# Filter temporaries stored channel by channel, a re-split prologue, and re-ordered work on both sides of the MLP stage

## The edit

`vsb` and `csb` hold a filter unit as channel, frequency, part (before: frequency, part, channel), with the bias copied to the same order (`b2cols`), so that the last subtraction writes runs of eight adjacent elements; the first addition now reads PSUM in strides. The prologue loads in batches of 4, 8, 8, 8 and 4 tiles, normalises 15 tiles on GpSimd, 15 on ScalarE and 2 on VectorE, builds the spectral weights after the first batch, and leaves all residual additions to after the normalisation: 12 tiles on GpSimd, 20 on VectorE with the temporary and the gain in PSUM. In step 0 ScalarE alone evicts `dft_w`. At the start of the MLP stage the first pair's inverse DFT is done for 24 of 32 channel groups inside `idft_h`, ScalarE evicts the last groups, and the weight split moves ahead. At the end of the stage GpSimd normalises the last tiles ahead of their scalings and additions. The second layer's spectral weights are built during `dft_w` instead of after the MLP stage.

```diff
 RS = PAIRS + LAG
-PRO_ACT = (7, 6, 6, 3)
+BATCH = (4, 8, 8, 8, 4)
...
 EVEN = KWS + 1
 PB = 8
...
+R_DVE = 20
+PARTS = 12
 EARLY = 13
+SOON = 24
+V_DVE = SOON // 2 + 2
+V_ACT = CGROUPS - V_DVE
...
+ROW0_BATCH = 2
+Z_DVE0 = TILES - sum(PRO_ACT) - sum(PRO_POOL)
...
-        vsb = at("vsb", [P, 2, GROUP, 2, HALF], o); o += size(vsb.shape)
-        csb = at("csb", [P, 2, GROUP, 2, HALF], o); o += size(csb.shape)
+        vsb = at("vsb", [P, 2, HALF, GROUP, 2], o); o += size(vsb.shape)
+        csb = at("csb", [P, 2, HALF, GROUP, 2], o); o += size(csb.shape)
...
+
+            def first_pair(s, a, b):
+
+                if a == 0:
+                    pe.wait_ge(h2_done, TILES * s)
+                for cg in (b - 2, b - 1):
+                    turned(s, cg)
+                t = slice(GROUP // 2 * a, GROUP // 2 * b)
+                for bank, m, h0 in ((6, DE, 0), (7, DO, H - ROWS)):
+                    dst = ps[:, bank - (2 if a else 0), 0:ROWS * GROUP * (b - a)]
+                    mm = pe.matmul(dst, m, v_of(s)[:, t, h0:h0 + ROWS, :], start=True, stop=True)
+                mm.then_inc(iw_soon if a == 0 else iw_mm, 1)
+
             def idft_h(s):
...
                     mm.then_inc(ih_mm, 1)
+                    if cg == SOON + 1:
...
                     mm.then_inc(f2_mm, 1)
 
             def mlp(s):
-                pe.wait_ge(h2_done, TILES * s)
-                for half in range(2):
-                    for v in (v_act, v_dve):
-                        pe.wait_ge(v, CGROUPS // 2 * s + CGROUPS // 4 * (half + 1))
-                    t = slice(HALF // 2 * half, HALF // 2 * half + HALF // 2)
-                    for bank, m, h0 in ((6, DE, 0), (7, DO, H - ROWS)):
-                        dst = ps[:, bank, TOK // 2 * half:TOK // 2 * half + TOK // 2]
-                        mm = pe.matmul(dst, m, v_of(s)[:, t, h0:h0 + ROWS, :], start=(half == 0), stop=True,
-                                       skip_group_check=True)
...
 
             pe.wait_ge(cst_in, 16)
             for s in range(len(STEPS)):
-                if s % IMAGES == 0:
+                if s == 0:
+                    dc_bias(0)
+                dft_w(s)
+                if s and s % IMAGES == 0:
                     dc_bias(s // IMAGES)
...
                 batch(BATCHES - 1, last=True)
                 act.wait_ge(y_done, (UNITS + 1) * (s + 1))
-                with act.Fori(0, CGROUPS // 4) as j:
+                with act.Fori(0, SOON // 4) as j:
                     for r in (0, 2):
                         v_out_(s, 4 * j + r, r)
+                for cg in (SOON, SOON + 2, *range(SOON + 4, CGROUPS)):
+                    v_out_(s, cg, cg % 4)
...
             dve.nop().then_inc(x_out, X_CREDIT)
-            build_spectral(0)
-            for b in range(TILES // PB):
-                dve.wait_ge(x_in[b], 16)
-                if b == TILES // PB // 2:
+            for b in range(len(BATCH)):
+                dve.wait_ge(x_in[b], 16 * (1 + (b == ROW0_BATCH)))
+                if b == ROW0_BATCH:
                     dve.wait_ge(row0_in, 16)
-                h0 = PB * ROWS * b
-                own_rows = slice(h0, h0 + PB * ROWS)
-                for t in range(PB):
-                    h = h0 + ROWS * t
+                t0 = sum(BATCH[:b])
+                own_rows = slice(ROWS * t0, ROWS * (t0 + BATCH[b]))
+                for t in range(t0, t0 + BATCH[b]):
+                    h = ROWS * t
                     own.add(bn(first, h, pst[:, h:h + ROWS, :]))
                 own.settle()
-                inverse_std(dve, own, pst[:, own_rows, 2], pva[:, :], prs[:, own_rows], pn0[:, :])
-                own.add(dve.scalar_tensor_tensor(pnm[:, own_rows], pst[:, own_rows, 1], -1.0, prs[:, own_rows],
-                                                 ALU.mult, ALU.mult))
-                own.settle()
-                dve.nop().then_inc(st_pro, 1)
-                for t in range(PB - PRO_ACT[b]):
+                n = ROWS * BATCH[b]
+                inverse_std(dve, own, pst[:, own_rows, 2], pva[:, 0:n], prs[:, own_rows], pn0[:, 0:n])
+                dve.scalar_tensor_tensor(pnm[:, own_rows], pst[:, own_rows, 1], -1.0, prs[:, own_rows],
+                                         ALU.mult, ALU.mult).then_inc(st_pro, 1)
+                if b == 0:
+                    build_spectral(0)
+                if b == 1:
+                    scale_spectral(0)
+                for t in range(t0 + PRO_POOL[b], t0 + BATCH[b] - PRO_ACT[b]):
                     for i in range(ROWS):
-                        h = h0 + ROWS * t + i
+                        h = ROWS * t + i
...
                 if t == R_POOL0:
                     dve.wait_ge(gain_in, 16)
+                    own.add(dve.tensor_copy(ps[:, 7, C:2 * C], gain1[:, :]))
                     dve.wait_ge(z_dve, Z_DVE0)
                     dve.wait_ge(z_act, sum(PRO_ACT))
+                    dve.wait_ge(z_pool, sum(PRO_POOL))
+                    own.settle()
                 else:
                     dve.wait_ge(r_dve, t - R_POOL0)
                 h = slice(ROWS * t, ROWS * t + ROWS)
-                own.add(dve.tensor_tensor(by_row(gz0[:, :, :]), ztile(0, ROWS * t), gains(gain1[:, :]), ALU.mult))
+                tmp = ps[:, 6].rearrange("p (h c) -> p h c", h=ROWS)
+                own.add(dve.tensor_tensor(by_row(tmp), ztile(0, ROWS * t), gains(ps[:, 7, C:2 * C]), ALU.mult))
                 own.settle()
-                dve.tensor_tensor(first[:, h, :], first[:, h, :], gz0[:, :, :], ALU.add).then_inc(r_dve, 1)
+                dve.tensor_tensor(first[:, h, :], first[:, h, :], tmp, ALU.add).then_inc(r_dve, 1)
 
             def combine(s, n, q, kws=GROUP):
...
 
                 dve.wait_ge(m2_mm, UNITS * s + n + 1)
-                bias = b2rep[:, q].rearrange("p r c -> p (r c)").unsqueeze(1).to_broadcast([P, kws, P])
-                v = vsb[:, q].rearrange("p j r c -> p j (r c)")[:, 0:kws]
-                cl = csb[:, q].rearrange("p j r c -> p j (r c)")[:, 0:kws]
-                src = ps[:, 4 + q, 0:P * kws].rearrange("p (j k) -> p j k", j=kws)
+                bias = b2cols[:, q].unsqueeze(2).to_broadcast([P, HALF, kws, 2])
+                v, cl = vsb[:, q, :, 0:kws], csb[:, q, :, 0:kws]
+                src = ps[:, 4 + q, 0:P * kws].rearrange("p (j r c) -> p c j r", j=kws, r=2)
                 dve.tensor_tensor(v, src, bias, ALU.add).then_inc(v_out, 1)
                 dve.wait_ge(v_out, UNITS * s + n + 1)
                 own.add(dve.tensor_scalar(cl, v, -LAM, LAM, ALU.max, ALU.min))
                 own.settle()
-                v, cl = vsb[:, q], csb[:, q]
                 if kws == 1 or isinstance(b, int) and b == 0:
-                    edge = yedge[:, 0 if kws > 1 else 1, :, :, q]
-                    ins = dve.tensor_tensor(edge, v[:, 0], cl[:, 0], ALU.subtract)
+                    edge = yedge[:, 0 if kws > 1 else 1, :, :, q].rearrange("p r c -> p c r")
+                    ins = dve.tensor_tensor(edge, v[:, :, 0], cl[:, :, 0], ALU.subtract)
                     if kws == 1:
                         ins.then_inc(y_done, 1)
                         return
                     own.add(ins)
-                    dst, v, cl = y_of(s)[:, q, :, 2:2 * GROUP], v[:, 1:], cl[:, 1:]
+                    dst, v, cl = y_of(s)[:, q, :, 2:2 * GROUP], v[:, :, 1:], cl[:, :, 1:]
                 else:
                     dst = y_of(s)[:, q, :, bass.ds(2 * GROUP * b, 2 * GROUP)]
-                dst = dst.rearrange("p c k -> p k c")
-                v, cl = (t.rearrange("p j r c -> p (j r) c") for t in (v, cl))
+                v, cl = (t.rearrange("p c j r -> p c (j r)") for t in (v, cl))
                 dve.tensor_tensor(dst, v, cl, ALU.subtract).then_inc(y_done, 1)
 
...
                     dve.wait_ge(x_out, X_CREDIT + TILES * s)
-                for q in range(2):
-                    if s == 0:
-                        for j in range(CGROUPS // 8):
-                            for r in (1, 3):
-                                a_out(s, q, j, r)
-                            residual(R_POOL0 + q * CGROUPS // 8 + j)
-                    else:
+                if s == 0:
+                    for t in range(R_POOL0, TILES):
+                        residual(t)
+                elif s % IMAGES:
+                    for q in range(2):
                         with dve.Fori(0, CGROUPS // 8) as j:
                             for r in (1, 3):
                                 a_out(s, q, j, r)
+                else:
+                    dve.wait_ge(spec_in, SPEC_IN * (s // IMAGES + 1))
+                    for cg in range(1, CGROUPS, 2):
+                        a_out(s, 2 * cg // CGROUPS, cg % (CGROUPS // 2) // 4, cg % 4)
+                        if cg // 2 < PARTS:
...
                 dve.wait_ge(y_done, (UNITS + 1) * (s + 1))
-                with dve.Fori(0, CGROUPS // 4) as j:
+                with dve.Fori(0, SOON // 4) as j:
                     for r in (1, 3):
```

(224 more changed lines are left out.)

19 lines of the change are left out of this document (10 added, 9 removed).

## The computation

```python
def layer(x):
    h = layer_norm(x, n1_g, n1_b)
    xf = rfft2(h, axes=(1, 2), norm='ortho')          # H x (W/2+1) x C, complex
    # eight blocks of 16 channels, complex 16 x 16 weights:
    o1 = relu(xf * w1 + b1)                           # relu on real and imaginary part
    o2 = softshrink(o1 * w2 + b2, 0.01)
    h = irfft2(o2, s=(H, W), axes=(1, 2), norm='ortho') + h   # h: the normalised input
    h = h + x
    r = h
    h = gelu(layer_norm(h, n2_g, n2_b) @ mw1 + mb1)   # 128 -> 512
    return h @ mw2 + mb2 + r                          # 512 -> 128
```

## Baseline

| | |
|---|---|
| median of three runs | 1789.91 us (1786.05 to 1791.61) |
| the profiled execution, its own time / its span | 1787.48 / 1785.7 us |
| busy: TensorE / VectorE / ScalarE / GpSimd | 92% / 67% / 52% / 35% |
| mean granted TensorE clock | 0.977 |
| prologue, up to the first `dft_w` | 0 to 91.9 us |
| first `dft_w`, 91.9 to 124 us | TensorE busy 32.0, GpSimd 0.0 us |
| filter of step 1, 546.6 to 649.0 us | TensorE busy 99.3, VectorE 87.8 us |
| start of the MLP stage of step 1, 678 to 700 us | TensorE busy 15.7 us at clock 0.77 |
| end of the MLP stage of step 0, 490 to 514 us | TensorE busy 19.6, GpSimd 21.4 us |
| first vector operation of `shrink` (L942), 128 x 512 | 685 ns |
| last vector operation of `shrink` (L959), 128 x 512 | 1044 ns over all its forms |

### Profiler output for the unedited kernel

How to read it: one execution, slowest core, us unless ns; L and a number is a source line. 1 busy time by engine, 2 the same in 40 slices (tenths; PEclk the granted TensorE clock), 3 DMA queues, 4 the chain that set the end, 5 groups by cost and what they waited for, 6 DMA issues and landing times.

```text
span 1785.7 us, 35087 instructions
## 1 busy us (share of the span) xinstructions
PE 1636.1 (92%) x11184; PEld 1453.6 (81%) x11184; DVE 1195.5 (67%) x2880; ACT 934.6 (52%) x1778; POOL 630.5 (35%) x756
## 2 busy tenths in 40 slices
PE   0099989999999998999999998999999999899999
PEld 0088878888889887888889887888888988688888
DVE  7959956666646976666664895666664697566663
ACT  4335426666634534666652452666663453466665
POOL 4800004777750001677781000477775000111111
PEclk9999989999998998999998999999999999999999
DMA  8210061333320033333330006133332003211111
GB/s 246 100 54 1 1 220 59 101 105 105 100 80 1 1 115 117 103 103 106 106 101 24 1 1 220 54 97 103 106 107 84 1 1 126 77 36 31 34 36 48
DMA packets 164896, 138.85 MB, mean 78 GB/s; under 512 B 9186, under 2 KB 127332, under 8 KB 164804
## 3 DMA queue, kind: packets, MB, share of 16 engines
q1 hardware_dynamic: 164516, 137.15, 24.0%
q10 hardware_dynamic: 288, 0.46, 0.1%
HBM read 70.47 MB, written 67.11 MB: 77 GB/s over the span
## 4 chain that ended last, share of the span: by engine, by line
PE 44%; DVE 21%; POOL 17%; issue 15%; ACT 1%; DVEq 1%; DMA 1%; SPq 0%; POOLq 0%; ACTq 0%
PE ps L641 13%; PE ps L496 7%; PE ps L590 6%; POOL arena L1191 6%; POOL gz L1160 4%; DVE vsb L942 4%; POOL gz L1164 4%; PE ps L632 4%; PE ps L634 3%; PE ps L633 3%; DVE csb L944 3%; DVE usb L931 3%; DVE usb L932 2%; POOL arena L1198 2%; PE ps L621 2%
## 5 line engine op out<-in xcount | busy, mean ns | idle before, releaser
L641 PEld LDWEIGHTS ps<-mw,gel 128*128 128x128 f32 x4096 | 533.2, 191 | 43.3
L641 PE MATMUL ps<-mw,gel 128*128 128x128 f32 x4096 | 536.4, 274 | 0.0
L751 ACT ACTIVATE gel<-ps,mb1f 128x512 f32<-128x512 f32 x512 | 351.6, 687 | 269.9 <-PE ps L634 238.7
L1198 POOL TENSOR_TENSOR arena<-arena,mb2rep 128x512 f32<-128x512 f32 x128 | 163.5, 1277 | 886.0 <-ACT hn L737 886.0
L632 PE MATMUL ps<-hth,mw1h 128*128 128x512 f32 x512 | 262.9, 513 | 8.1 <-DVE htl L1024 7.8
L1191 POOL TENSOR_SCALAR arena<-xnext,rstd,shift 128x128 f32<-128x128 f32 x384 | 168.4, 457 | 217.7 <-DVE shift L1127 217.7
L737 ACT ACTIVATE hn<-arena,shift,rstd 128x128 f32 (+1 forms) x512 | 221.6, 482 | 35.6 <-DVE shift L1127 35.6
L1007 DVE TENSOR_TENSOR arena<-ps,arena 128x512 f32 (+1 forms) x64 | 44.2, 691 | 266.0 <-PE ps L613 241.9
L496 PE MATMUL ps<-cst,arena 128*128 128x128 f32 x1024 | 130.2, 294 | 90.3 <-DVE arena L904 81.4
L634 PE MATMUL ps<-hth,mw1l 128*128 128x512 f32 x512 | 204.4, 399 | 0.0
L496 PEld LDWEIGHTS ps<-cst,arena 128*128 128x128 f32 x1024 | 129.4, 208 | 90.8 <-DVE arena L904 81.5
(11 more groups left out here) (92 smaller groups left out, 2428.8 us busy)
## 6 DMA issues: line engine op xcount, KB each, us to landing
arena<-aside SPq DMA_DIRECT2D x128, 256.0 KB, 5.0
aside<-gz SPq DMA_DIRECT2D x96, 256.0 KB, 3.0
between<-xout SPq DMA_DIRECT2D x62, 256.0 KB, 2.3
xnext<-between SPq DMA_DIRECT2D x62, 256.0 KB, 3.0
out_dram<-xout SPq DMA_DIRECT2D x62, 256.0 KB, 2.3
aside<-first SPq DMA_DIRECT2D x32, 256.0 KB, 2.0
xnext<-in_x_dram SPq DMA_DIRECT2D x31, 256.0 KB, 3.0
mw1raw<-in_L_mw_dram SPq DMA_DIRECT2D x4, 256.0 KB, 2.5
```

What stands on the lines that cost most here:

```text
L641: mm = pe.matmul(ps[:, r % 2, P * i:P * i + P], gel[:, r % 2, m, P * i:P * i + P], mw2[:, m, :], start=(m == 0 and i == 0), stop=(m == CHU ...
L751: act.activation(gel[:, r % 2, m, :], ps[:, 2 + m % 2], ACT.Gelu, bias=mb1f[:, m:m + 1]).then_inc(gelu_out, 1)
L1198: pool.tensor_tensor(t, t, b, ALU.add).then_inc(mb2_done, 1)
```

## Measured

The kernel now needs 5.0% less time.

The changed kernel takes 1699.08 us (median of four runs, 1697.59 to 1700.74); the kernel before took 1788.14 us beside it. The ratio is 0.950, 95% interval 0.948 to 0.952: 89 us faster. The forecast was 1722 us, range 1700 to 1745.

The account below looks back on a forecast made before the run. The prediction took four places as bounded differently: VectorE then TensorE in the filter, VectorE in the prologue, waits at the MLP stage's start and end. Gains of 19, 26, 12 and 11 us sum to 68, giving 1722 us, range 1700 to 1745.

Parts of the forecast that it names:

- Prologue: Before the first DFT: no GpSimd additions beside VectorE's small operations and 2 instead of 10 tiles normalised there; net 26 us.
- its 63 us: Prologue: estimated start of the first DFT, instead of 92 us, without the slowed VectorE operations and with fewer tiles there.
- The delay of 3 us: Before the first filter: charged because 12 tiles of about 2.6 us on GpSimd fill the first DFT's 32 us.
- Filter: VectorE's last subtraction falls from 1.06 to 0.69 us; TensorE then bounds; 0.13 us over 34 units and four steps, about 19 us.
- the 2.70 us: Filter: time per unit at which TensorE, busy 99.3 of 102.4 us, was to bound once VectorE fell to about 2.5 us.
- Start of the MLP stage: Waits for first sums and normalised rows: a quarter-size first pair and earlier split save about 3 us a step, 12 in all.
- End of the MLP stage: TensorE's two 4.4 us waits for GpSimd's normalisation go, and the late weight build too; 11 us.
- The late weight build: End of the MLP stage: its removal was counted within the 11 us gain, with no size of its own.
- The strongest counter-case: Filter: strided PSUM reads double the first addition to 1.4 us, VectorE bounds at 3.2 us, near 1800 us; slower given 0.02.

## Looking back

### Why the direction was right and the size too small

The main cause of the 89 us is the prologue: the first DFT along the width starts 36.85 us earlier, and only 0.4 us of that is lost in the DFT itself. The filter (27 us) and the end of the MLP stage (about 18 us) follow. The forecast put 26 us on the prologue, 19 on the filter, 12 on the start and 11 on the end of the MLP stage, 68 in all; the profiles show 36.4, 27.0, 4.6 and 18.4 us, 86.8 in all before rounding.

*Prologue: forecast a first DFT at 63 us and 3 us of delay behind it, 26 us net; measured 55.05 us and no wait at the filter.* The mechanism was right. In the kernel before, GpSimd added residuals in operations of 1.25 to 1.32 us while VectorE normalised, and VectorE's operations beside them took 1.14 to 1.18 us instead of 0.19. Holding GpSimd's additions back, with nothing else changed, started the first DFT at 57.0 instead of 91.9 us. The Trainium skill ("SBUF — State Buffer", section "Who interferes with whom") says that a VectorE instruction with two SBUF inputs, or in a two-port mode, and a GpSimd instruction that reads SBUF exclude each other for a whole instruction; the trace agrees, with VectorE stretched to about the length of one GpSimd addition.

The failed step is the size of this term: 26 us were counted, and 36.4 came. The forecast gave no sum for its 63 us, and it was too late even for the old split of the rows, which reached 57.0 us once GpSimd's additions were held back. Adding up mean durations of single instructions would overshoot by about as much: a statistics instruction has a mean of 0.415 us, but they overlap, and 16 of them stand in 5.38 us, 0.34 us apart. Over 64 of them that is 5 us, and the 24 small products of the weight build (means of 0.31 and 0.23 us, 0.16 us apart in the kernel before) make 3 more. That the 63 us came about in this way is not shown. The delay of 3 us did not come because the additions fitted beside the DFT, which ended at 87.5 us: GpSimd's 12 tiles ended at 86.4 us, and VectorE's 20 at 84.2 us, as its operations, with one operand in PSUM, kept 0.69 to 0.70 us each even beside GpSimd. That this shift was needed, and not only the early start, two runs show: with 24 of the 32 additions left on GpSimd, the kernel before gained nothing from the early start (1785.1 against 1782.8 us, 34.7 us of waiting at the first filter), and the changed kernel took 1731.1 instead of 1699.1 us.

*Filter: forecast 2.83 to 2.70 us a unit, 19 us; measured 2.83 to 2.65 us, and 27 us over four filters.* (0.13 us over 34 units and four steps is 17.7 us, not 19.) The bound was named rightly: VectorE's last subtraction fell from 1.06 to 0.69 us, and TensorE bounds since. But TensorE's busy time, from which the 2.70 us were taken, was no floor: over the same 670 instructions at full clock it fell from 94.8 to 90.6 us. The layout alone gave 20 to 22 us (1763.1 against 1782.8 us). The Trainium skill ("Vector Engine (DVE) Microarchitecture Reference", section "Measured stream behaviour on trn2") puts a destination that hops 4 KiB at every element at 1.71 ns per column, against 1.054 for runs of two or eight; here, with hops of 512 bytes before and runs of eight after, forms of 384 and 512 elements give 1.83 ns before ((1054 - 820) / 128) and 1.09 after ((693 - 553) / 128). The other part of the 27 us, about 6 us (27.0 less four times 5.2), is mostly clock: in the profile of before, the filters of steps 1 and 2 had a stretch at the lower of TensorE's two levels (1.2 instead of 2.4 GHz), 102.6 instead of 98.1 us, and in that of after only step 0's had one (96.6 against 92.9 us). The same kernels show it in one step and not in the next, so how much of it belongs to the change stays open.

*Start of the MLP stage: forecast 3 us a step, 12 in all; measured about 5.* From the last inverse DFT along the height to the first big matmul the time fell from 13.2 to 10.9 us, 9.5 us over four steps, but the part of the first pair put into `idft_h` (24 of 32 channel groups) made `idft_h`, that same inverse DFT, 1.2 us longer (28.87 to 30.03), 4.9 us over four steps. The forecast left this price out: matmuls moved ahead of a chain still take their time on an engine that is busy there (30.02 of 30.03 us). Nor did the wait for the normalised rows shrink: it was 10.8 us in the kernel before, 14.5 in the changed one, and 10.6 to 14.3 in the other five runs, with and without this part of the change. What is left of the chain is statistics, inverse root and normalisation, which the change does not touch. No run took this part of the change alone.

*End of the MLP stage: forecast 11 us; measured about 18,* the rest of the MLP stages' 25.3 us after the start (9.5), and 2.6 us in `dft_w`. TensorE's waits of 4.4 us for GpSimd went away, as forecast, and with them the stretch at the lower clock in `dft_w`: 32.5 and 33.2 to 30.15 us, which was not counted. With GpSimd's old order put back alone the kernel lost about 18 us. The late weight build, counted as a gain, gave little: in the kernel before, TensorE waited 4.9 us for it ahead of step 2, where GpSimd's last rows came no earlier (at 939.8 us, like the weights); now its products stand between the evictions of that step's `dft_w` and collide with GpSimd's additions, and this `dft_w` took 34.83 us, against 30.15 in its neighbours and 32.44 before. The timeline of the changed kernel shows the collision, two small products in 6.2 us, and TensorE waiting behind it:

```profile
878.74 6.20 DVE L912 TENSOR_TENSOR w1s<-wraw,cst 64x64 f32<-64x64 f32 x2
...
885.59 25.35 PE L524 MATMUL ps<-cst,arena 128*128 128x128 f32 x200 [2.89 <-DVE arena L344]
```

The strongest counter-case, that the first addition of `shrink` would pay for reading PSUM in strides, did not happen: 684 against 685 ns. The range, 1700 to 1745 us, missed the median of 1699.1 by 0.9 us; that it came so near owes something to luck, as the start of the MLP stage was put 7 us too high and the other three terms 26 us too low.

### What to carry to other kernels

When a short vector operation takes as long as some operation of GpSimd beside it, price the whole stage without that neighbour before moving any work; then ask where the neighbour's work can go, because taking it away alone only moves the wait. For a chain of equal instructions take the distance from start to start, not the mean duration. And when an idle gap of TensorE goes, look at the granted clock of what runs behind it, and count that too.

### What was not expected of the hardware

VectorE's multiplications and additions of two inputs over 512 elements took 0.68 and 0.69 us in the kernel before, where GpSimd did nothing beside them. Beside GpSimd's additions they took 1.09 and 1.65 us in the mean with both inputs in SBUF (the kernel before with GpSimd's additions held back), and 0.70 and 0.69 us with one input in PSUM (the changed kernel). No run moved that one input alone. The statistics instructions, with one input, kept 5.38 us for 16 beside GpSimd and without it.
